# Moving a half-size tile from the end to second place, with more filler products at the start

**Profile.** The page is one execution under the profiler, slowest core; times in us unless marked ns, Lnnn a source line. Parts: engine busy times, 40 slices in busy tenths (PEclk is TensorE's granted clock), DMA queues, the critical chain, the costliest instruction groups (busy, mean ns, idle before and its releaser), DMA issues.

```text
span 362.6 us, 4928 instructions; the slowest of 8 cores (356.9 to 362.6 us)
## 1 busy us (share of the span) xinstructions
PE 322.8 (89%) x1201; PEld 217.2 (60%) x1201; DVE 288.7 (80%) x298; ACT 235.2 (65%) x342; POOL 260.1 (72%) x181
## 2 busy tenths in 40 slices
PE   0047199799999999999999999999999998899997
PEld 0034187566566656665666566566656665568786
DVE  0403388898989999999999999999999997975800
ACT  0420458955986599659956995699479946954711
POOL 3777168799889988998998888696848473853410
PEclk9995579999999999999999999999999999899995
DMA  5876798499489749983995767456731600000000
GB/s 152 250 163 116 156 182 178 73 171 212 84 159 202 155 76 216 179 176 80 214 207 91 155 147 151 98 130 147 146 84 33 142 3 0 2 0 4 0 0 2
DMA packets 23569, 42.89 MB, mean 118 GB/s; under 512 B 15829, under 2 KB 18094, under 8 KB 21698
## 3 DMA queue, kind: packets, MB, share of 16 engines
q1 hardware_dynamic: 19166, 37.51, 51.0%
q10 hardware_dynamic: 1815, 4.40, 4.2%
q0 software_dynamic: 2560, 0.66, 2.4%
HBM read 41.85 MB, written 0.97 MB: 118 GB/s over the span
## 4 chain that ended last, share of the span: by engine, by line
PE 81%; ACT 6%; another core or an unknown queue 4%; issue 3%; DMA 3%; ACTq 1%; POOL 1%; DVE 0%; SPq 0%; DVEq 0%; POOLq 0%
PE bank L722 32%; PE bank L711 29%; PE bank L699 14%; ACT bank L845 3%; PE bank L745 3%; DMA embedding_rows<-in_tables,table_row 2%; PE bank L758 2%; ACT z_hi_pool L823 1%; POOL embedding_rows L471 1%; DMA ids_and_starts<-in_ids_and_starts 1%; ACTq L457 1%; ACT z_hi_own L823 0%; ACT w_hi L405 0%; DMA x_rows<-embedding_rows 0%
## 5 line engine op out<-in xcount | busy, mean ns | idle before, releaser
L389 POOL TENSOR_TENSOR z_lo_pool<-z_pool,z_hi_pool 128x1024 fp32r<-128x1024 f32 (+4 forms) x96 | 181.9, 1901 | 56.0 <-ACT z_hi_pool L823 48.1
L722 PE MATMUL bank<-z_full,w_full 128*128 128x512 f32 (+6 forms) x318 | 133.2, 555 | 0.0
L823 ACT ACTIVATE z_hi_pool<-z_pool 128x1024 fp32r<-128x1024 f32 (+4 forms) x98 | 82.7, 860 | 55.0 <-DVE z_pool L622 52.5
L845 ACT ACTIVATE bank<-bank,biases 32x512 f32<-32x512 f32 (+1 forms) x134 | 80.1, 598 | 31.9 <-PE bank L699 14.4
L471 POOL DMA_INDIRECT embedding_rows<-in_tables,table_row x80 | 77.6, 970 | 26.1 <-issue 12.5
L722 PEld LDWEIGHTS bank<-z_full,w_full 128*128 128x128 f32 (+3 forms) x318 | 60.5, 193 | 45.2 <-issue 40.3
L622 DVE TENSOR_TENSOR z_pool<-x_wide,bank 128x1024 f32<-128x1024 f32 (+2 forms) x90 | 83.6, 953 | 4.0 <-ACT bank L845 2.6
L711 PE MATMUL bank<-z_hi_pool,w_hi 128*128 128x512 f32 (+5 forms) x169 | 72.0, 430 | 3.8 <-ACT z_hi_pool L823 3.5
L622 DVE TENSOR_TENSOR z_full<-x_wide,bank 128x1536 f32<-128x1536 f32 (+5 forms) x45 | 70.6, 1570 | 0.7 <-PE bank L722 0.7
L711 PE MATMUL bank<-z_hi_pool,w_lo 128*128 128x512 f32 (+5 forms) x169 | 62.7, 375 | 0.0
L699 PE MATMUL bank<-z_lo_pool,w_hi 128*128 128x512 f32 (+5 forms) x169 | 60.9, 429 | 0.5 <-POOL z_lo_pool L389 0.3
(11 more groups left out here) (39 smaller groups left out, 162.0 us busy)
## 6 DMA issues: line engine op xcount, KB each, us to landing
x_wide<-x_rows SPq DMA_DIRECT2D x28, 640.0 KB
x_pairs<-x_rows SPq DMA_DIRECT2D x21, 390.0 KB
x_pairs<-x_rows SPq DMA_DIRECT2D x21, 156.0 KB
x_base<-x_rows SPq DMA_DIRECT2D x21, 78.0 KB
embedding_rows<-in_tables,table_row POOLq DMA_INDIRECT x80, 7.1
x_wide<-x_rows SPq DMA_DIRECT2D x4, 320.0 KB
top<-in_Wt SPq DMA_DIRECT2D x2, 512.0 KB
x_pairs<-x_rows SPq DMA_DIRECT2D x5, 195.0 KB
```

The lines of the kernel that those rows point to most:

```text
L389: eng.tensor_tensor(lo[r], z_of(kind, n)[r, m, cols], hi[r].bitcast(F32), ALU.subtract).then_inc(lo_made[kind], 1)
L722: ins = nc.tensor.matmul(acc[:, cols], w_of, z_full[r, n % FULL_RING, c - c0, cols], start=(c == 0), stop=(final and c == c1 - 1))
L823: nc.scalar.activation(z_hi[kind][r, n % HI_RING[kind], m, 0:COLS[j]], z_of(kind, n)[r, m, 0:COLS[j]], ACT.Copy).then_inc(hi_made[kind], 1)
L845: nc.scalar.activation(h[q * QUARTER:(q + 1) * QUARTER, cols], acc[src, cols], ACT.Relu, bias=bias[src]).then_inc(done, 1)
```

**Timings so far.**

| what | value |
| --- | --- |
| median of 3 executions | 366.15 us (364.98 to 366.72) |
| the profiled execution | 364.21 us, span of its slowest core 362.6 us |
| spans of the cores | 356.9 to 362.6 us |
| TensorE matmul busy | 322.8 us (89%) |
| VectorE busy | 288.7 us (80%) |
| GpSimd busy | 260.1 us (72%) |
| ScalarE busy | 235.2 us (65%) |
| 45 to 50 us, in the first tile's layer 1 | granted clock 0.50, TensorE 5.00 us busy, VectorE 5.00 us busy |
| chain that ended last | PE 81%, ACT 6%, another core or an unknown queue 4%, issue 3%, DMA 3% |

**Task.**

```python
e = jnp.stack([tbl_f[ids[:, f]] for f in range(39)], axis=1)      # (2048, 39, 16)
h = x = e
for i, S in enumerate([128, 128, 128]):
    Wr = Ws[i].reshape(39, h.shape[1], S)                          # h has 39, 64, 64 fields
    out = relu(einsum('bfd,bgd,fgs->bsd', x, h, Wr) + bs[i][None, :, None])
    h, direct = (out[:, :64], out[:, 64:]) if i != 2 else (None, out)
    outs.append(direct)
z = concatenate(outs, axis=1).sum(-1)                              # (2048, 256)
t = relu(concatenate([z, dense_ctx], 1) @ W_top1 + b_top1)         # 272 -> 512
y = relu(t @ W_top2 + b_top2) @ W_top3                             # 512 -> 256 -> 1
```

**Patch.** The tiles become 16, 16 and seven times 32 rows; the last tile, and with it the second part of the tower, has 32 rows in place of 16. Thirteen filler products in place of five stand ahead of the first layer 0. Behind that layer 0, five more filler products of 512 columns, with layer 1's weights as both operands, are written to `acc2`, which layer 2 starts afresh later.

```diff
--- before.py
+++ after.py
@@ -40,7 +40,7 @@
 FULL_ROWS = TILE // DIM
 
 
-TILE_ROWS = (FULL_ROWS // 2,) + (FULL_ROWS,) * (ROWS // FULL_ROWS - 1) + (FULL_ROWS // 2,)
+TILE_ROWS = (FULL_ROWS // 2,) * 2 + (FULL_ROWS,) * (ROWS // FULL_ROWS - 1)
 TILES = len(TILE_ROWS)
 LAST = TILES - 1
 FIRST_ROW = [sum(TILE_ROWS[:j]) for j in range(TILES + 1)]
@@ -80,7 +80,8 @@
 FIRST = len(PLAN) - 1
 UNIT = {k: max(n for layer in PLAN for n, kind in layer if kind == k) for k in ("full", "pool", "own")}
 FULL_RING = 2
-WARM_UP = 5
+WARM_UP = 13
+BRIDGE = 5
 LO_BEHIND = 3
 EARLY_LO = 2
 
@@ -776,6 +777,9 @@
                 nc.tensor.matmul(acc0[:, 0:2 * P], w_raw[0][0:PAIR_ROWS, 0, :], w_raw[0][0:PAIR_ROWS, 0:2, :],
                                  start=True, stop=True)
             contract(0, 0, acc0)
+            pe.wait_ge(w_hi_made[1], 1)
+            for _ in range(BRIDGE):
+                nc.tensor.matmul(acc2[:, :], w_hi[1][:, 0, :], w_hi[1][:, 0:QUARTERS, :], start=True, stop=True)
             for j in range(TILES):
                 if j:
                     pe.wait_ge(out1, FINISHES[1] * j)
```

**Outcome.** The edit hardly moved the run time (+0.48%).

| | before | changed |
| --- | --- | --- |
| median of 20 executions | 364.92 us | 367.07 us |
| ratio to before | | 1.0048, 95% interval 1.0027 to 1.007 |
| profiled execution: spans of the cores | 356.9 to 362.6 us | 360.2 to 365.8 us |
| TensorE busy, slowest core | 322.8 us (89%) | 331.0 us (90%) |

The kernel became slower by half a per cent, about 1.8 us. In three of the 20 executions of the changed kernel (383 to 388 us) some cores were held back by a lower clock as a whole; the ratio leaves them out.

What follows compares the result with a forecast made beforehand. TensorE was taken to bound the middle, so only idle time could move. 366.15 - 1.7 (end) + 5.5 (second small tile) - 1.3 (finishes) - 1.0 (clock) + 1.3 (transfers) gave about 369.0 us, 8 in 10 between 363.5 and 372.5.

Steps and rivals of the forecast that it cites:

- the last tile: Kernel's end: a 32-row layer 0 covers layer 1's finish, saving 2.2 us; wider final finish and sum return 0.5 us.
- The charge for a second 16-row tile: Head: GpSimd's ten gathers and 11 subtractions take about 25 us against TensorE's 20.5 us; 4 to 7 us slower.
- The start: First tile's stage: narrower finishes credited 1.3 us, and a higher clock in layer 1 from the fillers credited 1 us.
- the way to the other side: Head: tile 1's rows gathered 6 us earlier, clock kept, second small tile costing 2 us; 363 us; over 0.5% faster: 0.22.
- The transfers of tile 2: Head: tile 2's transfers have a stage half as long to run in; 1.3 us slower.

**Why the prediction was right in its direction and wrong in its terms.**

The forecast was 369.0 us, 2.85 us more than the 366.15 us it started from, and measured was 1.8 us more (367.07 us, ratio 1.0048, interval 1.0027 to 1.007). The direction was right and the size 1.1 us too large; the ratio lies just inside half a per cent, an outcome that was given 0.20, against 0.58 for a larger loss. The terms missed by more than 1.1 us and cancelled, so that the time came near is luck.

- **The step that failed is the last tile: the prediction had a gain of 1.7 us there, and it is a loss of 2.9 us. That is the main cause of the measured loss.** It said that a 32-row last tile covers the finish of layer 1 of the tile before it (true: that idle time, 2.24 us of a 10 us window, went) and charged only 0.5 us for wider finishes, 1.7 us of gain in all. It overlooked that in the last tile TensorE waits for all eight finishes of layer 1 ahead of layer 2. With 256 columns ScalarE is through them within the 6.4 us of the tower layer that stands there; with 512 columns they end 9.3 us behind layer 1, and TensorE idles 3.44 us on all cores and then runs at the lower clock (0.50) for some 3 to 5 us. The time from VectorE's copy of h for layer 2 of the seventh tile to the end grew by 20.3 us for 17.4 us of work added to TensorE, a loss of 2.9 us. With that wait alone moved behind the first three quarters of layer 2, the kernel took 361.53 us (ratio to before 0.9925, interval 0.988 to 0.9969), and the same part 106.4 in place of 111.6 us, which is 2.3 us less than before plus the added work. So the forecast gain at the end was there, and 5.2 us of wait and clock lay on top of it.
- **The charge for a second 16-row tile, 4 to 7 us, was right in size; its reason was not.** From ScalarE's finish of layer 2 of tile 0 to that of tile 1 the kernel before takes 36.6 us for 35.5 us of TensorE's work, the changed one 28.2 us for 20.5 us: 6.6 us more beyond the work. The prediction put the charge down to GpSimd, whose ten gathers and eleven subtractions make about 25 us. With no gather in that stage it still took 27.4 us, so the gathers are worth 0.8 us of it (at most 1.1 us by VectorE's copies). The trace suggests ScalarE, around the small tile's layer 2: with the gathers gone it is busy 9.70 of 10 us there and TensorE 7.60 us, twice waiting about 1 us for a rounding. No run takes work off ScalarE alone, so this is argued and not shown. A finish of 32 x 256 takes 0.43 us and one of 32 x 512 takes 0.64 us, so half the columns cost two thirds. The Trainium skill, page "ScalarE: Activation LUTs", section "What ACT_TABLE_LOAD costs", gives 0.833 ns for each element on top of a fixed part of about 280 ns where the bias is a pointer. The slope agrees, (0.64 - 0.43) / 256 = 0.82 ns; the fixed part is 0.22 us here.
- **The start was undersized.** It was credited 1.3 us for narrower finishes and 1.0 us for the clock. Measured, tile 0 is done (the finish of its layer 2 begins) at 64.8 us in place of 73.7 us, for 2.4 us less work: a gain of 6.5 us, 4.8 us of it behind the start of layer 0 of tile 1. (By VectorE's copy of h for tile 0's layer 2, which comes earlier, the gain is 5.9 us.) The fillers bring none of it: with the tiles alone tile 0 is done at 64.4 us, with the fillers alone at 75.2 us. The clock was no more than 0.50 to 0.88 from 38 to 42 us with them, against 0.50 to 0.58 before. What brings it is the smaller tile 1. In the kernel before, the four cores whose start is not held wait 2.2 to 5.7 us for tile 1's rows; with 20 gathers in GpSimd's opening run in place of 25, and the old tiles, all eight wait, 2.1 to 5.3 us, and tile 0 is done at 73.2 us, hardly sooner than 73.7 us. With the small tile 1 no core waits for these rows. The shorter opening run adds to that: with the small tile 1 and 25 gathers four cores passed their first h copy at 43.8 to 45.2 us, tile 0 was done at 67.5 us, and the kernel took 372.14 us. The prediction named the way to the other side, at 363 us: the first stage stops waiting for data, keeps the clock, and the small tile costs only 2 us. The first of these came true, the clock did not, and the small tile and the last wait took more than the start gave.
- **The transfers of tile 2 were charged 1.3 us, and cost nothing that shows apart** from the stages above; from tile 2 to tile 6 the kernels take 143.6 and 144.0 us.

In sum, means over the cores and by VectorE's copies: -5.9 us at the start, +5.8 for the second small tile, +2.9 at the end, +0.4 between. That is 3.1 us in the profiled executions (359.9 and 363.0 us of mean span, the sum being off by rounding); over 20 executions it is 1.8 us of the slowest core.

What stays open: what holds an engine on one die until the opening run of gathers ends, and why the fillers alone took 367.82 us. The trace names neither a semaphore of the core nor a transfer of its queues, and no run tried it apart. How much of the second small tile's cost is ScalarE's is open too.

**What to carry to other kernels.**

A tile size is also a term in every wait that is placed for the old size. Before a last tile is made larger, list the waits that stand only there, ask what each one protects, and put it directly ahead of that. In this kernel a small tile in second place cost 6.6 us beyond TensorE's work, where the engines that finish its layers also serve the wide tile that follows; at the end the old one had cost 2.2 us of idle time. If a stage waits for data, as tile 0's did, a smaller next tile can win more than the filler products that were meant to help, which won nothing here. Gathers issued early in one long run can hold back the first tile; their number is worth a run of its own.

**What the runs showed of the hardware.**

- **A long run of gathers on GpSimd went with another engine being held on four cores at once.** With 25 gathers in the run (three kernels) four cores passed the first h copy at 41.2 to 45.2 us and the other four at 32.1 to 37.8 us; with 30 the four were at 49.5 to 52.3 us. They were always the four cores of one die, die 1 in one kernel and die 0 in the others. With 20 gathers (four kernels) no core passed it later than 38.5 us; VectorE was still held there, for at most 4.0 us, on all four cores of one die in two of these kernels and on one core in a third. The held engine was VectorE at one fixed instruction, or ScalarE, with its operands and semaphores there by the program, and with 25 or 30 gathers it went on 3.6 to 7.1 us behind the start of the last gather. A fixed place in the program would suit a held fetch of instructions. The Trainium skill, page "Runtime: NRT & Kernel Launch", section "Instruction fetch mechanics", says that each sequencer fetches its program in blocks over a DMA queue of its own. The traces do not bear this guess out: on the four held cores with 30 gathers the hold ends at 46.0 to 48.8 us, and their instruction queues record nothing from the start of the kernel until 59.7 us.
- **An idle stretch of 3.44 us late in the kernel was followed by the half clock**, on the slowest core from 333.8 us to about 338 us and on the other seven for some 3 to 5 us. The last part of the kernel lost 1.8 us beyond the gap, the mean of the cores.
